# Starting the attention steps after six plain tiles instead of eight, with the prologues of both layers rearranged

**Trace summary.** One profiled execution on the slowest core, in us unless ns is written; L12 is line 12 of the kernel. 1 busy time (PEld: TensorE's weight loads), 2 busy tenths in 40 slices (PEclk: granted clock), 3 DMA queues, 4 the chain that ended last, 5 costly groups with the idle time before them and its releaser, 6 DMA issues. The chain is left out here.

```text
span 1772.3 us, 28220 instructions
## 1 busy us (share of the span) xinstructions
PE 1677.9 (95%) x9240; PEld 890.2 (50%) x9240; DVE 1064.3 (60%) x2324; ACT 857.2 (48%) x1650; POOL 749.1 (42%) x673
## 2 busy tenths in 40 slices
PE   9899999999996999699999978899999999997998
PEld 6333333333335887588888853333333333336664
DVE  5987888778815777122222248687888787813221
ACT  1376767677642433122222210467766767643443
POOL 5747565766001766311111137867666643000000
PEclk9899999999998999799999988899999999998999
DMA  8454555444218100499999957888778845214000
GB/s 200 79 104 93 113 111 98 96 99 97 68 44 283 38 28 22 144 350 351 349 353 349 321 165 161 155 147 162 143 162 149 151 94 97 68 44 155 0 0 12
DMA packets 123010, 250.59 MB, mean 141 GB/s; under 512 B 24723, under 2 KB 26131, under 8 KB 122517
## 3 DMA queue, kind: packets, MB, share of 16 engines
q1 hardware_dynamic: 92724, 189.61, 40.6%
q0 software_dynamic: 20480, 42.04, 11.6%
q10 hardware_dynamic: 9696, 17.57, 2.8%
HBM read 155.15 MB, written 42.64 MB: 112 GB/s over the span
## 5 line engine op out<-in xcount | busy, mean ns | idle before, releaser
L794 DVE TENSOR_REDUCE a1mx<-a1sc 128x1 f32<-128x512 f32 x512 | 331.0, 683 | 93.1 <-PE a1sc L552 92.4
L794 DVE TENSOR_REDUCE a0mx<-a0sc 128x1 f32<-128x512 f32 x512 | 327.6, 684 | 81.3 <-PE a0sc L552 80.8
L738 ACT ACTIVATE a0probs<-a0st 128x512 f32<-128x512 f32 x512 | 277.6, 594 | 149.3 <-PE a0st L573 147.0
L738 ACT ACTIVATE a1probs<-a1st 128x512 f32<-128x512 f32 x512 | 277.6, 594 | 147.1 <-PE a1st L573 144.1
L1251 PEld LDWEIGHTS m0wide<-m0gxT,m0w 128*128 128x128 f32 x1536 | 183.1, 193 | 31.8 <-issue 31.6
L1251 PE MATMUL m0wide<-m0gxT,m0w 128*128 128x128 f32 x1536 | 183.7, 277 | 1.7 <-ACT m0gxT L1304 1.7
L1480 POOL DMA_INDIRECT m0gx<-token_rows,m0tokens x64 | 60.7, 949 | 237.0 <-PE m0tp L1230 225.9
L587 PE MATMUL a1o_ps<-a1probs,a1vz 128*32 128x512 f32 x1024 | 137.3, 609 | 0.2 <-ACT a1probs L738 0.2
L587 PE MATMUL a0o_ps<-a0probs,a0vz 128*32 128x512 f32 x1024 | 137.2, 608 | 0.2 <-ACT a0probs L738 0.2
L573 PE MATMUL a1st<-a1qst,a1kst 49*128 49x512 f32 x512 | 130.2, 502 | 7.1 <-DMA a1qst<-a1mrow 7.0
L573 PEld LDWEIGHTS a1st<-a1qst,a1kst 49*128 49x128 f32 x512 | 48.6, 184 | 173.4 <-ACT a1probs L738 131.3
(11 more groups left out here) (255 smaller groups left out, 2686.5 us busy)
## 6 DMA issues: line engine op xcount, KB each, us to landing
m0w<-in_gate_up SPq DMA_DIRECT2D x64, 768.0 KB, 6.2
m0w<-in_down SPq DMA_DIRECT2D x64, 256.0 KB, 6.8
expert_rows<-m0eo ACTq DMA_DIRECT2D x64, 256.0 KB, 7.1
a0kst<-a0halves SPq DMA_DIRECT2D x96, 128.0 KB, 4.2
a1kst<-a1halves SPq DMA_DIRECT2D x96, 128.0 KB
a0qst<-a0halves SPq DMA_DIRECT2D x93, 128.0 KB, 4.5
a1qst<-a1halves SPq DMA_DIRECT2D x93, 128.0 KB, 5.5
a0scr_u<-a0u SPq DMA_DIRECT2D x32, 256.0 KB
```

Of the source, the lines that this page charges most:

```text
L738: nc.scalar.activation(probs[g % PROBS][:, 2 * pair + e, :], st[:, n % BANKS, :], ACT.Exp, scale=scale).then_inc(exp_set, 1)
L794: dve.tensor_reduce(mx[q % 2][:, col:col + 1], sc[:, sc_use[gs, j] % BANKS, :], AX.X, ALU.max, negate=True).then_inc(max_set, 1)
```

**Timings so far.**

- median of 3 runs: 1776.61 us (1772.97 to 1777.05)
- profiled execution, its own time: 1774.07 us
- its span: 1772.3 us
- mean granted TensorE clock: 0.974
- TensorE matmul busy: 1677.9 us, 95%
- VectorE busy: 1064.3 us, 60%
- ScalarE busy: 857.2 us, 48%
- GpSimd busy: 749.1 us, 42%

**Computes.**

```python
# layer 0: rotary embedding on q and k; layer 1: none. 16 heads of 16, sequence 512, batch 8
x = x + L0_attention(layernorm(x), ctx, ...)
x = x + L0_mixture(layernorm(x), ...)        # 64 experts, top 6
x = x + L1_attention(layernorm(x), ctx, ...)
x = x + L1_ffn(layernorm(x), ...)            # 8 routes, top 2

# one attention
q, k, v = Wq @ xn + bq, Wk @ ctx + bk, Wv @ ctx + bv
scores = q.T @ k / 4
prob   = softmax(scores, axis=-1)
out    = Wo @ (prob @ v.T).T + bo
```

**Modification.**

- Step 0 begins after six plain tiles (`LEAD - EARLY`); steps 0 and 2 then make two plain tiles each, and all others one. The second quad's maxima are turned at step 1 instead of step 4, and the stacks of k0 and q0 of batch 1 are laid out at steps 1 and 2.
- VectorE splits k1 as well, and in layer 1 also q1; GpSimd adds one tile's expert rows of batch 1 in layer 1 instead.
- In layer 0 the last six batches of X are loaded before the stacks, and their moments are taken batch by batch during the steps, not in one run at the start. In layer 1 the moments of batch 1 are taken among the first maxima.
- In layer 1 ScalarE writes the ones into `kst`. The order of the first projections and the number of warming matmuls differ, and the bias sum comes before the split of q0.

```diff
+EARLY = 2
@@ class Loaded
-    runs = 2
+    runs = B - 1
     def run_of(self, b):
-        return int(b >= 2)
+        return max(0, b - 1)
@@ class Collected
+    def in_sem(self, b, t, k):
+        return self.late_in if (b, t) == (0, 1) and k >= TOP // 2 else self.rows_in[b][t]
...
+    def added_on_pool(self, pool, b, t, buffers, chain):
+        i = CT * b + t
+        pool.wait_ge(self.rows_in[b][t], 16 * TOP)
+        for k in range(TOP):
+            pool.tensor_tensor(self.X[:, i, :], self.X[:, i, :], buffers[TOP * t + k], ALU.add).then_inc(chain, 1)
+            pool.wait_ge(chain, k + 1)
@@ attention
-        FIRST = [("k0", 0), ("bo", 0), ("v0", 0), ("v1", 0)]
-        FIRST.insert(4 if collected else 1, ("q0", 0))
-        FIRST += [("k1", 0), ("q1", 0), ("k0", 1), ("q0", 1)]
+        FIRST = [("k0", 0), ("bo", 0), ("v0", 0), ("v1", 0), ("q0", 0), ("k1", 0), ("q1", 0)] if collected else \
+                [("k0", 0), ("q0", 0), ("bo", 0), ("k1", 0), ("q1", 0), ("v0", 0), ("v1", 0)]
+        FIRST += [("k0", 1), ("q0", 1)]
+        def plain_of(g):
+            made = {0: (LEAD - 2, LEAD - 1), 1: (LEAD,), 2: (LEAD + 1, LEAD + 2)}.get(g, (g + LEAD,))
+            return [gs for gs in made if gs < B * STEPS]
+        def turned_in(g):
+            q = 1 if g == 1 else g // MT + 1
+            return q if (g == 1 or g % MT == 0 and g > 0) and q < QUADS * B else None
+        def ones_on_scalar(p):
+            nc.scalar.activation(kst[p][:].rearrange("p i (a c) -> p (i a) c", c=128),
+                                 ident[:].unsqueeze(1).broadcast_to([128, PAIRS * N // 128, 128]),
+                                 ACT.Identity, bias=1.0, scale=0.0).then_inc(ones_set, 1)
@@ sync
+            if not collected:
+                sp.wait_ge(weights_in, weight_dmas)
+                rows.on_sync(sp, range(2, B))
             sp.wait_ge(ones_set, 4)
             load_stacks("k0", 0)
             load_stacks("q0", 0, range(1))
-            if not collected:
-                rows.on_sync(sp, range(2, B))
             for name in ("k1", "q1"):
                 load_stacks(name, 0)
             store_row_max(0)
-            load_stacks("k0", 1)
...
+                    if b == 0 and s in (1, 2):
+                        load_stacks(("k0", "q0")[s - 1], 1)
@@ tensor
-                for _ in range(40):
+                for _ in range(22):
                     pe.matmul(misc[:, 0:128], ident[:], ident[:], start=True, stop=True)
-            for n in range(late):
+            for n in range(len(FIRST) - 1):
                 if FIRST[n] == ("q0", 0):
-                    keep_warm(sc[:, 0, :], 14 if collected else 2, N)
+                    keep_warm(sc[:, 0, :], 12 if collected else 4, N)
...
-            for gs in range(LEAD):
+            for gs in range(LEAD - EARLY):
                 keep_warm(banks[1], 1, C)
                 plain_scores(gs, 0)
                 if gs == MT:
                     turn_max(0)
-                if gs >= LEAD - CT and late < len(FIRST):
-                    first_half(late, gs - (LEAD - CT))
-                else:
-                    keep_warm(banks[1], 1, C)
+                keep_warm(banks[1], 1, C)
                 plain_scores(gs, 1)
@@ tensor, step(g)
+                plain = plain_of(g)
                 shifted_scores(g, 0)
-                if gs < B * STEPS:
-                    plain_scores(gs, 0)
+                if plain:
+                    plain_scores(plain[0], 0)
+                if len(plain) == 2:
+                    plain_scores(plain[0], 1)
...
                 shifted_scores(g, 1)
-                if gs < B * STEPS:
-                    plain_scores(gs, 1)
+                if len(plain) == 2:
+                    plain_scores(plain[1], 0)
+                if plain:
+                    plain_scores(plain[-1], 1)
@@ vector
             if collected:
-                ones_beside(dve)
+                for p in range(2):
+                    ones_beside_values(dve, p)
                 cut_first("k0")
                 for t in range(CT):
                     rows.first_on_vector(dve, 0, t, BUFFERS[0])
                 moments_at_once(0)
+                normalise_first()
+                rows.first_on_vector(dve, 1, 0, BUFFERS[1], range(TOP // 2))
+                bias_of_outputs()
+                cut_first("q0")
+                cut_first("k1")
+                rows.first_on_vector(dve, 1, 0, BUFFERS[1], range(TOP // 2, TOP))
+                moments = moments_of_batch(1)
             else:
...
+                cut_first("k0")
+                bias_of_outputs()
+                cut_first("q0")
+                cut_first("k1")
+                shuffle_unit("q1", 0)
+                moments = iter(())
-            for gs in range(LEAD):
+            for gs in range(LEAD - EARLY):
                 for j in range(QUAD):
                     maximum(gs, j)
-                if gs == MT + 1:
+                    next(moments, None)
+                if gs == 1:
+                    if collected:
+                        cut_first("q1")
                     shuffle_unit("k0", 1)
@@ vector, step(g)
-                if collected and s == 1 and b + 2 < B:
+                if s == (4 if collected and b == 0 else 1) and b + 2 < B:
                     moments = moments_of_batch(b + 2)
-                if not collected and g == 0:
-                    moments = moments_of_the_rest()
-                for j in range(QUAD):
-                    if gs < B * STEPS:
-                        maximum(gs, j)
-                    next(moments, None)
+                for gs in plain_of(g) or [None]:
+                    for j in range(QUAD):
+                        if gs is not None:
+                            maximum(gs, j)
+                        next(moments, None)
@@ gpsimd
             if collected:
                 for b in range(2):
                     rows.first_on_pool(pool, b, BUFFERS[b])
+                rows.added_on_pool(pool, 1, 1, BUFFERS[1], pool_chain)
                 for k in range(3):
                     rows.round_on_pool(pool, 2, k)
+                normalise(1)
+                rows.round_on_pool(pool, 2, 3)
             else:
...
-            rotate_and_cut("k1", 0)
-            if collected:
-                normalise(1)
-                rows.round_on_pool(pool, 2, 3)
-            rotate_and_cut("q1", 0)
+                rotate_and_cut("q1", 0)
```

More of the change, by code:

```diff
@@ L77 @@
 class Loaded:
-    runs = 2
+    runs = B - 1
     def __init__(self, nc, ctx, X, mem, x):
         self.X, self.mem, self.x = X, mem, x
-        self.x_in = [ctx.enter_context(nc.semaphore(f"x_in{n}")) for n in range(B // 2)]
+        self.x_in = [ctx.enter_context(nc.semaphore(f"x_in{n}")) for n in range(2)]
     def run_of(self, b):
-        return int(b >= 2)
+        return max(0, b - 1)
     def on_sync(self, sp, batches):
@@ L91, in on_sync, with stats_on_vector @@
             sp.dma_start(self.X[:, CT * b:CT * (b + 1), :], self.x[b].rearrange("(t p) n -> p t n", p=128))\
-              .then_inc(self.x_in[b // 2], 16)
-    def stats_on_vector(self, dve, i):
-        dve.wait_ge(self.x_in[i // (2 * CT)], 32)
+              .then_inc(self.x_in[b // 2 > 0], 16)
+    def stats_on_vector(self, dve, b, t):
+        i = CT * b + t
+        dve.wait_ge(*((self.x_in[0], 16 * 2) if b < 2 else (self.x_in[1], 16 * (B - 2))))
         return dve.bn_stats(self.mem["stats"][:, i, :], self.X[:, i, :])
@@ L108, in __init__ @@
         self.rows_in = [[ctx.enter_context(nc.semaphore(f"rows_in{p}{t}")) for t in range(CT)] for p in range(2)]
+        self.late_in = ctx.enter_context(nc.semaphore("late_in"))
         self.rows_added = ctx.enter_context(nc.semaphore("rows_added"))
@@ L112, in run_of, with rounds_before @@
         return b
+    def rounds_before(self, b, t, k):
+        return TOP * (b // 2) + k - (TOP // 2 if (b % 2, t) == (0, 1) else 0)
     def offset(self, i, k):
         return bass.IndirectOffsetOnAxis(self.mem["index"][:, i, k:k + 1].bitcast(U32), 0)
+    def in_sem(self, b, t, k):
+        return self.late_in if (b, t) == (0, 1) and k >= TOP // 2 else self.rows_in[b][t]
     def first_on_pool(self, pool, b, buffers):
@@ L120, in first_on_pool @@
                 pool.indirect_dma_start(out=buffers[TOP * t + k], out_offset=None, in_=self.mem["expert_rows"],
-                                        in_offset=self.offset(CT * b + t, k)).then_inc(self.rows_in[b][t], 16)
+                                        in_offset=self.offset(CT * b + t, k)).then_inc(self.in_sem(b, t, k), 16)
     def round_on_pool(self, pool, b, k):
@@ L126, in round_on_pool @@
             rows_in = self.rows_in[b % 2][t]
-            if TOP * (b // 2) + k:
-                pool.wait_ge(rows_in, 16 * (TOP * (b // 2) + k))
+            pool.wait_ge(rows_in, 16 * self.rounds_before(b, t, k))
             pool.sem_inc(self.mem["passed"], 1)
@@ L131, in round_on_pool, with first_on_vector @@
```

(163 more changed lines are left out.)

**Effect.** The kernel now needs 2.5% more time.

The changed kernel took 1820.68 us (median of 4 runs, 1817.79 to 1823.4), the kernel before 1776.51 on the same chip: 1.0253 times as long, with a 95% interval of 1.0229 to 1.0277. The forecast was 1769.6 us.

The account below looks back on a forecast made before the run. Where the change acts, two ramps of plain tiles and waits for stored maxima were taken to hold TensorE. Terms 7 + 2 + 2 - 4 = 7 us gave 1769.6 us, between 1759 and 1778.

Parts of the forecast that it names:

- Layer 0 now gets that pattern too: 4 us lost.: Layer 0 after step 4: moments in every batch, as in layer 1 (438.8 us against 433.8), cost 4 us.
- Steps 0 to 3: no change: Layer 0, steps 0 to 3 (23.7 us): the wait that goes pays for two more tiles, 4.8 us of VectorE.
- 2 us gained: Layer 1, steps 0 to 3: from 18.6 to about 16.6 us, with their moments moved later.
- is not held by its own work: Where the change acts: two ramps hold TensorE, eight plain tiles before each layer's first shifted step and waits for stored maxima.
- 7 us sooner: Layer 0's first shifted matmul, at 55.35 us before: 7 us sooner, though X's remaining 3 MB ahead of the stacks take back part.
- 2 us sooner: Layer 1's start: k1 no longer held by the bias sum, but sixteen moment operations eat most of that; 2 us sooner.
- The way to the other side: X's rows hold back layer 0's first stacks: no sooner start, 4 us and 4.8 us paid, about 1781 us; slower had 0.13.

**Why the prediction was wrong.**

**The step that failed: "Layer 0 now gets that pattern too: 4 us lost."** The pattern is the moments (mean and variance for the layer norm of a later batch) taken batch by batch: one small VectorE operation behind each row maximum of some four steps, instead of one run over all batches at the start. The forecast took its price from layer 1, which had it already and whose steps from the fifth on lasted 5 us longer than layer 0's. In layer 0 steps 16 to 95 went from 287.6 to 323.9 us: 36.3 us, the main cause of the 44. Putting only layer 0's moments back into one run brought the changed kernel from 1820.7 to 1789.5 us; putting only that part of the change into the kernel before made it 35 us slower, in a single execution. The rest of the change, forecast to gain 11 us, lost 14 (1789.5 against 1775.3).

**Why layer 1's price did not carry over.** The difference between two layers also hid a part of layer 1's own price: there a batch's first four steps with moments took 16.0 us, and those of batch 6, which has none, 14.0, so five batches pay about 10 us and not 4. With one moment operation behind each maximum VectorE becomes the pace: in layer 0 it was busy 16.2 of 16.7 us in the first quad of batch 3 (a quad is the four steps of four heads; this one took 14.2 us before). With the same operations at one a step, steps 16 to 95 cost 3.3 us instead of 36.3. In layer 0 two things make the dense pattern worse. First, the operations are longer there: GpSimd rotates and splits beside them. The profile of line 219, which squares an estimate, in the changed kernel: batches 1 to 5 in layer 0, batches 1 to 4 in layer 1 (durations min/median/max in ns):

```profile
L219 DVE TENSOR_TENSOR a0err<-a0rstd x15: 495/697/830, 138.5 to 408.0; 128x2 f32<-128x2 f32 x15
...
L219 DVE TENSOR_TENSOR a1err<-a1rstd x12: 142/146/151, 1235.6 to 1416.2; 128x2 f32<-128x2 f32 x12
```

It is one operation on 128x2 elements, 697 ns at the median in layer 0 and 146 in layer 1. Over steps 16 to 95 of both layers, each of the 79 moment operations on 128x2 elements (lines 206 to 225) that overlapped an elementwise GpSimd instruction took 0.33 to 1.00 us, and each of the 51 others 0.14 to 0.22. All 79 ended within 0.03 us after the end of a GpSimd instruction that they overlapped: they lasted until it was done. In layer 0 54 of 65 overlapped one, in layer 1 25 of 65. The Trainium skill, SBUF — State Buffer, section "Who interferes with whom", says that a VectorE instruction with two inputs in SBUF contends with a GpSimd instruction that reads SBUF, and that `tensor_reduce` never does on this chip. The trace agrees on both: 0.69 to 0.98 us beside a GpSimd instruction, 0.14 without, and the maxima stay at 0.68 us in either case. Three operations with one input (lines 209 to 215) were lengthened too: 0.72 to 1.00 us beside GpSimd's work, 0.16 with the moments two steps sooner, where they met none.

Second, TensorE, held up by the maxima for 13.1 us in steps 16 to 95, dropped to the lower clock inside the next quad in four of the five batches. The mean granted clock of those second quads was 0.76 to 0.91, and they took 18.2 to 21.3 us instead of 14.3. In batch 5 the clock stayed full after the same waits, and the quad took 16.7 us. If all five had taken 16.7, the loss would have been about 24 us, so some 12 of the 36.3 are the clock's: an estimate from these quads. With the moments two steps sooner, where 20 of the 65 operations met GpSimd's work instead of 54, 20 of the 36.3 us came back.

**"Steps 0 to 3: no change" in layer 0 and "2 us gained" in layer 1.** They took 5.0 and 6.2 us more. The forecast had it that TensorE "is not held by its own work" where the change acts, and let the row-maximum wait that goes pay for the two added tiles at VectorE's pace. The wait went, but TensorE set the pace: with the added matmuls of the tiles and of projections it was busy 26.0 of 28.8 us in layer 0 (18.1 of 23.7 before) and 23.1 of 24.8 us in layer 1 (17.1 of 18.6 before). In layer 0 the mean granted clock also fell, from 0.83 to 0.72; in layer 1 it was 0.80 and is 0.79. How the 5.0 us of layer 0 split between the two is not shown.

**"7 us sooner" and "2 us sooner" at the start.** Layer 0 started 2.5 us sooner: its first stacks, now issued behind X's rows, held TensorE for 2.52 us, and the first plain tile came at 32.34 us instead of 35.12. From there to the first shifted matmul the mean granted clock was 0.56 and not 1.00, so six tiles took 20.4 us where eight had taken 20.2. The start itself wavers: in three further kernels with the same code ahead of step 0 the wait for the stacks was 3.0 to 5.6 us, and layer 0 started between 1.8 us sooner and 1.2 us later than in the kernel before. Layer 1 started 9.2 us sooner, counted from layer 0's last shifted matmul, more than forecast, but kept none of it. GpSimd, which now adds one tile's rows as well, had no term in the forecast, and it is later: normalising batch 2 came 648.1 us after that same matmul instead of 637.9, which is 52.1 us after layer 1's first shifted matmul instead of 32.7. The timeline of the changed kernel shows who waited:

```profile
1199.30 2.11 POOL L1032 TENSOR_SCALAR a1xn<-X,a1minus,a1rstd 128x512 f32<-128x512 f32 x2
...
1201.56 2.05 PE L559 MATMUL a1misc<-a1xn,a1wq 128*128 128x512 f32 x2 [6.89 <-POOL a1xn L1032]
```

TensorE stood for 6.89 us at step 10, its matmuls then took 2.05 us instead of 1.12, and steps 0 to 15 of layer 1 took 75.1 us instead of 59.5. The gain at the start was given back there. With eight plain tiles ahead of the steps again and all else as changed, TensorE did not wait for GpSimd, and those steps took 63.9 us.

**What held.** The stores of the maxima no longer delay step 4, and the bias sum holds back k1 in layer 1 for 0.20 us instead of 2.11. The way to the other side was seen in X's rows, which cost 2.5 us of waiting (up to 5.6 in the other kernels), and not in the moments.

**Open.** How much the two tiles are worth alone, since the kernel with eight tiles ahead differed from the changed one mostly where both have the same code; and how the loss in layer 0 splits between the longer operations beside GpSimd's work and the place of the moments in the quad. Why the clock stayed full in batch 5 is open too.

**What to carry to other kernels.**

Price small operations moved into a pipelined loop by the engine's free time between two of the results that others wait for, in the very loop that gets them: VectorE's average load of 60% said nothing here, and a price from a sister loop with other neighbours on GpSimd does not carry over. Spread them thin: one a step cost 3.3 us here, four a step 36.3. A start that comes sooner is worth only as much as the slowest engine that feeds the steps also comes sooner.

**What the runs showed of the hardware.**

A VectorE operation on two elements a partition took 0.15 us alone and up to 1.00 us beside an elementwise GpSimd instruction of 1.27 us, longer than a maximum over 512 elements (0.68 us); it ended within 0.03 us after the GpSimd instruction did. Beside a GpSimd instruction that only issued a gather it kept to 0.14 to 0.22 us. And the granted clock fell after a stretch in which the profile shows TensorE busy for 15.60 of 16.74 us and then 3.48 of 5.03 us, held up by the maxima: the 21.2 us that begin with those 5.03 ran at a mean of 0.76 of 2.4 GHz. After the same in batch 5, 15.61 of 16.75 us and then 3.49 of 5.03, it stayed full.
